# Two-layer graph convolution with residual and layer norm on one core: ScalarE writes the first layer's bias into the product's PSUM bank

## Chip, cores and metric

One core of one Trainium2 chip. The metric is the device time of one launch in microseconds. The kernel before: median of 3 runs 2735.19 us (2734.47 to 2735.91).

## The reference

100,000 nodes with 256 features (fp32), 12,500 random edges taken in both directions, and a self loop at every node: 125,000 directed edges, sorted by their target. Two layers of the same form, then a residual and a layer norm:

```
sage(x) = l2norm(mean_of_neighbours(x) @ Wl.T + bl + x @ Wr.T)
h   = relu(sage(x))            # W1l, b1l, W1r
y   = sage(h)                  # W2l, b2l, W2r
out = layernorm(x + y)         # over the 256 features, eps 1e-5
```

Most nodes have only their self loop. For them the neighbours' mean is the node's own row, so a layer is `l2norm(x @ (Wl + Wr).T + bl)`. The other nodes ("columns" in the code) are done apart, by gathers.

## The kernel before, in words

**Dense part.** All nodes are taken as if they had only their self loop: 512-node tiles, three tile slots (SLOTS), two 256-node steps a tile, six steps (PAIRS) for one pass over the slots, 391 steps in all. A step u works on 256 nodes as two 128-row halves, so a product fills one PSUM bank (128 x 512 fp32). Both layers' banks are double buffered (ps_z1, ps_z2).

**Order inside a step u.** Each engine runs its instructions in the order in which they are written out, and semaphores tie them together.

- TensorE (step, line 773): layer 1 of u+1 (layer_1, line 740), layer 2 of u (layer_2, line 759; the data are those of step u-1), then the columns' products (products, L300 and L302) and transposes (L282, L284) if the step has them, then the four transposes of h of step u (L792). Each layer is one bf16 matmul of a 128 x 128 ones matrix with the bias split in three bf16 parts (L752), which puts the bias in the bank, and four fp32 matmuls of 256 columns (L755), which the profile lists as eight.
- ScalarE (step, line 886): copy of the transposed h to SBUF (copy_hT, L884), relu with the inverse norm of u (L893), the columns' output (finish, L868), the layer norm's square root (deviation, L853), the columns' transposed copies (L291) and means (mean, L274; the storing DMAs of store_own, L860, follow them), the squares of layer 1 of u+1 and their root (squares_1, L876, L879), the squares of layer 2 and their root (squares_2, L842, L847), the columns' squares (norms, L311, L315).
- VectorE (step, line 1208): the columns' inverse norms (L204, L207), the inverse norm, residual and statistics of layer 2 (residual, L204 to L1186), the normalised output (normalise, L1197), the inverse norm of layer 1 of u+1 (norm_1, L204, L207), the columns' sums (column_sum, L224 to L245), and the preparation of lists and blocks of columns.

In residual, VectorE already writes the second layer's bias into ps_z2 (L1181) in all steps but those of the first two stages; in the first stages the second layer's bias still comes from L752.

**Stages.** After five passes of preparation (30 steps), the edge list is sorted beside the dense steps: a search for eight maxima (L1246) and a replacement (L1254) come once in three steps, on VectorE (84 steps). After some transition steps, 25 blocks of eight columns are done beside six steps each: sums in steps 0, 1, 2, 3, 4 and 5 of a block (SUM), means and transposes in steps 1, 3, 4 and 6 (TURN), products and squares in 2, 4, 5 and 7 (MULTIPLY), outputs in 3, 5, 6 and 8 (FINISH), where a number of 6 or more is the next block's step 0 or later. So on TensorE a step k of the six has: k=0 and k=3 only transposes, k=1 and k=4 products and transposes, k=2 and k=5 only products. Then come plain dense steps to the end of the dense part. SyncE loads and stores the tiles; GpSimd issues the indirect gathers and scatters.

**Second layer of the columns.** A second part of the program (second_layer, from line 1303) gathers rows of h and scatters the results. The change does not touch it.

The loop order that decides when a bank is free, cut to its core:

```
# TensorE                         # ScalarE
layer_1(i, k + 1)                 copy_hT(u); relu(u) -> h_made
layer_2(i, k, ...)                finish; deviation
products; transposes (columns)    copy_transposed; mean; store_own
wait h_made u+1; transposes of h  squares_1(i, k + 1); squares_2(i, k, ...)
                                  norms
```

Of the kernel before, what the change touches and what calls it, by code (L numbers as in the profile page):

```python
# [12 lines left out]
P = 128  # L13
N = 100000
E = 125000
D = 256
# [15 lines left out]
PAIRS = 2 * SLOTS  # L32
# [319 lines left out]
def dense_and_first(nc, stack, v, b):  # L352


    sem, sems, x, out, h_all = v["sem"], v["sems"], v["x"], v["out"], v["h_all"]
    W, ident, bias3, ones3 = v["W"], v["ident"], v["bias3"], v["ones3"]
# [3 lines left out]
    def sb(name, shape, dt=F32):  # L360
        return stack.enter_context(nc.sbuf_tensor(name, shape, dt))

    def pb(name):
# [19 lines left out]
    hT_made, hT_copied, z2_made, z2_squared, z2_normed = map(  # L383
        sem, ("hT_made", "hT_copied", "z2_made", "z2_squared", "z2_normed"))
    bias2 = sb("bias2", [P, 2, D])
    z2_free, bias2_in = sem("z2_free"), sem("bias2_in")
    z1_rooted, z1_step, z2_rooted, z2_step = map(sem, ("z1_rooted", "z1_step", "z2_rooted", "z2_step"))
    y_made, y_stats, y_aggr, y_rooted, y_rstd, o_made = map(
# [140 lines left out]
    def is_tail(i):  # L529
        return isinstance(i, int) and i == TRI  # L530

    with nc.Block() as block:
# [201 lines left out]
        @block.tensor  # L734
        def _(pe):
            pe.wait_ge(ready, 1)
            pe.sem_inc(s["transposed"], CB)
            pe.sem_inc(s["multiplied"], 2)
            pe.wait_ge(ones_ready, 2)
            pe.wait_ge(weights_ready, 1)  # L740
            pe.wait_ge(bias_in, 16 * 2)

            def layer_1(i, k):

                t, j = k // 2, 2 * (k % 2)
                if k % 2 == 0:
                    pe.wait_ge(xT_in[t], 16 * i + 16)
                layer(ps_z1[k % 2], xTt[t][:, j:j + 2], W["w1s_sb"], 0, z1_made)

            def layer(z, aT, w, number, made, seeded=False):  # L750
                if not seeded:
                    te.matmul(z[:], ones3[:], bias3[:, number], start=True, stop=False)  # L752
                for r in range(2):
                    for h in range(H):
                        last = te.matmul(z[:, r, :], aT[:, r, h, :], w[:, h, :], start=False, stop=(r == 1 and h == H - 1),  # L755
                                         skip_group_check=seeded)
                last.then_inc(made, 1)

            def layer_2(i, k, par, seeded=True):

                u = PAIRS * i + k
                pe.wait_ge(hT_copied, u)
                pe.wait_ge(z2_free, u)
                if isinstance(u, int) and u == 1:
                    pe.wait_ge(weights_ready, 2)
                layer(ps_z2[par], hT, W["w2s_sb"], 1, z2_made, seeded)

            def step(i, k, now=None, before=None, early=False, total=None, seeded=2):
                u = PAIRS * i + k
                if k < PAIRS - 1 and not is_tail(i):  # L770
                    layer_1(i, k + 1)
                elif k == PAIRS - 1:
                    layer_1(i + 1, 0)
                delayed(pe, i, k, 1, early, lambda: layer_2(i, k, (k + 1) % 2, bool(seeded) and not (seeded == 1 and k == 0)))
                for block, j in beside(MULTIPLY, k, now, before):
                    col["products"](pe, block, j)
                    col["products"](pe, block, j + 1)
                for block, j in beside(TURN, k, now, before):
                    col["transposes"](pe, block, j)
                    col["transposes"](pe, block, j + 1)  # L780
                if total is not None and k == CARRY:
                    carry_over(pe, total, s, b, v, nc, 0)
                if total is not None and k == CARRY + 3:
                    col["transposes"](pe, total, 0)
                if total is not None and k == CARRY + 4:
                    col["products"](pe, total, 0)
                pe.wait_ge(h_made, u + 1)
                if isinstance(u, int) and u == 0:
                    pe.wait_ge(ident_made, 2)
                for r in range(2):  # L790
                    for h in range(H):
                        last = te.transpose(ps_hT[:, r, h * P:(h + 1) * P],  # L792
                                            ht[k // 2][:, 2 * (k % 2) + r, h * P:(h + 1) * P], ident[:])
                last.then_inc(hT_made, 1)

            def alone(i):
                for j in range(CB):
                    col["transposes"](pe, i, j)
                    col["products"](pe, i, j)

            def prepare(n):
                if n == SPREAD:
                    pe.wait_ge(counted, 1)
                    pe.wait_ge(below_made, 2)
                    te.matmul(spread[:, 0:1], below[:], cnt[:], start=True, stop=True)
                    te.matmul(spread[:, 1:2], onesf[:], cnt[:], start=True, stop=True).then_inc(spread_ready, 1)

            def between(k):
                if k == 2 * PAIRS - 1:
                    pe.wait_ge(diag_ready, 1)  # L810
                    te.matmul(spread, onesf[:], diag[:], start=True, stop=True).then_inc(spread_ready, 1)

            layer_1(0, 0)
            loops(pe, step, lambda: layer_2(TRI, 1, 0), prepare, between=between, alone=alone)

        @block.scalar
        def _(act):
# [8 lines left out]
            for r in range(2):  # L826
                act.dma_start(bias3[0:3, :, r, :],
                              bpart[0:1].rearrange("o t (l n) -> o t l n", l=2)).then_inc(bias_in, 16)

            act.dma_start(bias2[:], bass.AP(v["b2"].tensor, 0, [[0, P], [0, 2], [1, D]])).then_inc(bias2_in, 16)  # L830
            act.sem_inc(s["mean_made"], 2)
            act.sem_inc(s["drained"], 2)
# [29 lines left out]
            def finish(i, j, columns=2):  # L862

                act.wait_ge(s["normed"], CB // 2 * i + j // 2 + 1)
                for n in range(columns):
                    q = CB - 1 - j - n
                    act.wait_ge(s["stored"][q], 16 * i)
                    se.activation(b["col_out"][:, q, :], b["ps_col"][n], ACT.Relu,  # L868
                                  scale=b["col_rn"][:, n:n + 1]).then_inc(s["drained"], 1)
# [16 lines left out]
            def step(i, k, now=None, before=None, early=False, total=None, seeded=2):  # L886
                u = PAIRS * i + k
                delayed(act, i, k, 1, early, lambda: copy_hT(u))
                act.wait_ge(z1_normed, u + 1)
                if k % 2 == 0:  # L890
                    act.wait_ge(h_out[k // 2], 16 * i)
                for r in range(2):
                    last = se.activation(ht[k // 2][:, 2 * (k % 2) + r, :], ps_z1[k % 2][:, r, :], ACT.Relu,  # L893
                                         scale=rn1[:, r:r + 1])
                last.then_inc(h_made, 1)
                for block, j in beside(FINISH, k, now, before):
                    finish(block, j)
                delayed(act, i, k, 3, early, lambda: deviation(i, k, (k + 1) % 2))
                for block, j in beside(MULTIPLY, k, now, before):
                    col["copy_transposed"](act, block, j)  # L900
                    col["copy_transposed"](act, block, j + 1)
                for block, j in beside(TURN, k, now, before):
                    col["mean"](act, block, j)
                    col["mean"](act, block, j + 1)
                    store_own(block, j)
                if total is not None and k == CARRY + 2:
                    col["mean"](act, total, 0)
                    store_own(total, 0, 1)
                if total is not None and k == CARRY + 4:
                    col["copy_transposed"](act, total, 0)  # L910
                if total is not None and k == CARRY + 5:
                    finish(total, 0, 1)
                if k < PAIRS - 1 and not is_tail(i):
                    squares_1(i, k + 1)
                elif k == PAIRS - 1:
                    squares_1(i + 1, 0)
                delayed(act, i, k, 1, early, lambda: squares_2(i, k, (k + 1) % 2))
                for block, j in beside(MULTIPLY, k, now, before):
                    col["norms"](act, block, j)
                if total is not None and k == CARRY + 4:  # L920
                    col["norms"](act, total, 0, 1)
# [732 lines left out]
```

## Time and profile before

| | |
|---|---|
| median of 3 runs | 2735.19 us |
| profiled execution, its own time | 2733.03 us |
| its span, first to last instruction | 2731.3 us |
| busy in the span | PE 2585.6 us (95%), VectorE 2380.4 (87%), ScalarE 2086.9 (76%), GpSimd 1649.8 (60%) |
| mean granted TensorE clock | 0.992 |

A matmul's row in the profile lasts longer than the time to the next matmul's start, since they are pipelined and their ends are modelled; so starts are subtracted here, not durations added. ScalarE's and VectorE's rows overlap by about a tenth of a microsecond when nothing holds the later one back. Some matmul records are missing, the bias matmuls' among them (a gap of their length stands where one is missing).

### The profile page before, as it was taken

Reading aid. Unit: us, or ns where it says so; the run is one execution under the profiler, and the core shown is the slowest. Engines: PE = TensorE matmul, PEld = TensorE weight load, DVE = VectorE, ACT = ScalarE, POOL = GpSimd, SP = SyncE. Lnnn points to the kernel's source line nnn. Section 1 sums busy time; section 2 is a strip of 40 time slices with the busy share of each in tenths; the row PEclk is TensorE's granted clock in tenths of the full one; section 3 lists DMA queues with packets and bytes.
Section 4 is the critical chain, followed back from the end, with each engine's and each line's share of the span. In section 5 each row is a group of like instructions: output and inputs, shape, how many; then the busy total and the mean of one; then the engine's idle time right before and its main releaser. Section 6 shows DMA issues by size and latency. Waiting matters only on the chain. (4 is left out here: it accounts for less than half of the span.)

```text
span 2731.3 us, 63068 instructions
## 1 busy us (share of the span) xinstructions
PE 2585.6 (95%) x13402; PEld 2207.6 (81%) x13561; DVE 2380.4 (87%) x9130; ACT 2086.9 (76%) x7789; POOL 1649.8 (60%) x1718
## 2 busy tenths in 40 slices
PE   7999999999999999999999999999999698888886
PEld 6778888788888888888888888888888577777775
DVE  6989999998888888888888888899999799999996
ACT  5777777777777878877777887888888577777775
POOL 1035555547777777777777773544444167777775
PEclk9999999999999999999999999999999899999998
DMA  6676766777777777777777777777777556666663
GB/s 209 237 247 235 239 234 232 232 268 246 241 241 251 235 240 246 243 238 244 248 243 232 245 244 238 252 263 252 251 266 250 188 185 189 188 189 191 189 189 111
DMA packets 296982, 625.57 MB, mean 229 GB/s; under 512 B 65386, under 2 KB 169833, under 8 KB 296918
## 3 DMA queue, kind: packets, MB, share of 16 engines
q1 hardware_dynamic: 200832, 492.73, 52.4%
q0 software_dynamic: 65760, 104.47, 14.1%
q10 hardware_dynamic: 30326, 27.68, 3.0%
q8 instruction: 21, 0.34, 0.1%
q14 instruction: 43, 0.35, 0.0%
HBM read 339.82 MB, written 288.51 MB: 230 GB/s over the span
## 5 line engine op out<-in xcount | busy, mean ns | idle before, releaser
L755 PE MATMUL ps_z1b<-w1s_sb,xT_tile 128*128 128x256 f32 x1560 | 369.3, 380 | 9.7 <-issue 3.9
L663 POOL DMA_INDIRECT listing<-a_val,a_idx x224 | 218.1, 974 | 265.0 <-DVE a_idx L1252 203.4
L755 PE MATMUL ps_z1a<-w1s_sb,xT_tile 128*128 128x256 f32 x1568 | 372.1, 380 | 3.4 <-DMA xT_tile<-xT 2.0
L755 PE MATMUL ps_z2b<-w2s_sb,hT 128*128 128x256 f32 x1560 | 369.8, 380 | 4.0 <-DVE ps_z2b L1181 2.1
L755 PE MATMUL ps_z2a<-w2s_sb,hT 128*128 128x256 f32 x1568 | 370.8, 380 | 2.6 <-ACT hT L884 1.2
L755 PEld LDWEIGHTS ps_z2b<-w2s_sb,hT 128*128 128x128 f32 x1560 | 297.1, 191 | 47.9 <-ACT hT L884 3.5
L755 PEld LDWEIGHTS ps_z2a<-w2s_sb,hT 128*128 128x128 f32 x1568 | 298.0, 190 | 44.8 <-ACT hT L884 2.2
L755 PEld LDWEIGHTS ps_z1a<-w1s_sb,xT_tile 128*128 128x128 f32 x1568 | 299.4, 191 | 37.8
L755 PEld LDWEIGHTS ps_z1b<-w1s_sb,xT_tile 128*128 128x128 f32 x1560 | 297.0, 190 | 37.4 <-issue 0.3
L1197 DVE TENSOR_SCALAR o_tile<-o_tile,mv,rstd 128x256 f32<-128x256 f32 x782 | 302.0, 428 | 14.4
L1178 DVE BATCH_NORM_STATS2 stats<-o_tile 128x6 f32<-128x256 f32 x782 | 294.4, 418 | 13.4
L311 ACT ACTIVATE col_junk<-ps_col 128x256 bf16<-128x256 f32 x402 | 150.1, 379 | 158.2 <-PE ps_col L302 158.2
L1408 POOL DMA_INDIRECT gathered<-h_all,get_idx x200 | 201.4, 1007 | 112.9 <-DVE get_idx L1581 51.5
L1414 POOL DMA_INDIRECT out<-col_out,put_idx x200 | 211.7, 1059 | 76.7 <-issue 56.8
L691 POOL DMA_INDIRECT gathered<-x,src_i x200 | 196.0, 980 | 102.2 <-PE ps_colT L284 48.5
L678 POOL DMA_INDIRECT got<-edge_records,e_idx x208 | 201.6, 969 | 72.4 <-issue 61.1
L695 POOL DMA_INDIRECT redirect<-slot_i,put_i x200 | 206.9, 1035 | 60.9 <-issue 60.3
L884 ACT COPY hT<-ps_hT 128x512 f32<-128x512 f32 x391 | 223.7, 572 | 25.4 <-issue 13.6
L727 POOL DMA_INDIRECT r_got<-redirect,r_idx x200 | 190.8, 954 | 81.6 <-issue 63.1
L792 PE MATMUL ps_hT<-ident,h_tile 128*128 128x128 f32 x1564 | 236.6, 274 | 3.7 <-ACT h_tile L893 3.5
L693 POOL DMA_INDIRECT own<-x,dst_i x200 | 195.0, 975 | 62.3 <-issue 55.9
L282 PE MATMUL ps_colT<-ident,mean 128*128 128x128 f32 x804 | 161.2, 283 | 75.4 <-ACT mean L274 75.3
(214 smaller groups left out, 6700.6 us busy)
## 6 DMA issues: line engine op xcount, KB each, us to landing
xT_tile<-xT SPq DMA_DIRECT2D x195, 512.0 KB, 5.1
x_tile<-x SPq DMA_DIRECT2D x195, 512.0 KB
h_all<-h_tile SPq DMA_DIRECT2D x195, 512.0 KB, 5.8
out<-o_tile SPq DMA_DIRECT2D x195, 512.0 KB, 2.9
self_x<-own ACTq DMA_DIRECT2D x201, 128.0 KB
h_all<-col_out SPq DMA_DIRECT2D x201, 128.0 KB
own<-h_all SPq DMA_DIRECT2D x201, 128.0 KB
x_own<-self_x SPq DMA_DIRECT2D x201, 128.0 KB
```

Source lines behind the costliest of these rows:

```text
L663: nc.gpsimd.indirect_dma_start(listed_at, bass.IndirectOffsetOnAxis(a_idx[n][:, q:q + 1], 0), a_val[n][:, q:q + 1], None, bounds_check=P * ...
L678: nc.gpsimd.indirect_dma_start(got[:, q, :], None, v["recs"], bass.IndirectOffsetOnAxis(v["e_idx"][:, q:q + 1], 0)).then_inc(rec_got, 16)
L691: nc.gpsimd.indirect_dma_start(b["gathered"][:, q, 0:D], None, x, bass.IndirectOffsetOnAxis(v["src_i"][:, q:q + 1], 0)).then_inc(s["gather ...
L693: nc.gpsimd.indirect_dma_start(b["own"][:, q, 0:D], None, x, bass.IndirectOffsetOnAxis(v["dst_i"][:, q:q + 1], 0)).then_inc(s["own"][q], 16)
L695: nc.gpsimd.indirect_dma_start(v["redirect"], bass.IndirectOffsetOnAxis(v["put_i"][:, q:q + 1], 0), v["slot_i"][:, q:q + 1], None, bounds_ ...
L755: last = te.matmul(z[:, r, :], aT[:, r, h, :], w[:, h, :], start=False, stop=(r == 1 and h == H - 1), skip_group_check=seeded)
L792: last = te.transpose(ps_hT[:, r, h * P:(h + 1) * P], ht[k // 2][:, 2 * (k % 2) + r, h * P:(h + 1) * P], ident[:])
L884: se.copy(hT[:].rearrange("p r h c -> p (r h c)"), ps_hT[:].rearrange("p r c -> p (r c)")).then_inc(hT_copied, 1)
L1178: last = ve.bn_stats(stats[:, r, :], ot[t][:, j + r, :])
L1197: last = ve.tensor_scalar(ot[t][:, j + r, :], ot[t][:, j + r, :], mv[:, par, r, 0:1], rstd[:, r:r + 1], ALU.subtract, ALU.mult)
L1408: nc.gpsimd.indirect_dma_start(b["gathered"][:, q, 0:D], None, table, bass.IndirectOffsetOnAxis(get_idx[j // HB][:, q % HB:q % HB + 1], 0) ...
L1414: nc.gpsimd.indirect_dma_start(out, bass.IndirectOffsetOnAxis(put_idx[j // HB][:, q % HB:q % HB + 1], 0), b["col_out"][:, q, :], None, bou ...
```

## The change

Layer 1's bias is no longer put in the bank by TensorE. ScalarE copies it from a tile in SBUF (bias1, the bias in all partitions, twice side by side) into the bank whose relu of this step has just been made, after the columns' means and ahead of the squares of layer 1. TensorE waits for that copy before it adds its four matmuls onto it; the copy that layer 1 of step u+1 waits for is that of step u-1. The first two products keep their bias matmul. bias1 comes by one DMA on ScalarE's queue at the start, ahead of that of bias2.

```diff
@@ setup
     bias2 = sb("bias2", [P, 2, D])
+    bias1 = sb("bias1", [P, 2, D])
+    z1_seeded, bias1_in = sem("z1_seeded"), sem("bias1_in")
@@ TensorE, layer_1
-                layer(ps_z1[k % 2], xTt[t][:, j:j + 2], W["w1s_sb"], 0, z1_made)
+                first = isinstance(i, int) and i == 0 and k < 2
+                if not first:
+                    pe.wait_ge(z1_seeded, PAIRS * i + k - 1)
+                layer(ps_z1[k % 2], xTt[t][:, j:j + 2], W["w1s_sb"], 0, z1_made, not first)
@@ ScalarE, start
+            act.dma_start(bias1[:], bass.AP(v["b1"].tensor, 0, [[0, P], [0, 2], [1, D]])).then_inc(bias1_in, 16)
             act.dma_start(bias2[:], bass.AP(v["b2"].tensor, 0, [[0, P], [0, 2], [1, D]])).then_inc(bias2_in, 16)
@@ ScalarE, step, behind the means
+                if isinstance(u, int) and u == 0:
+                    act.wait_ge(bias1_in, 16)
+                act.wait_ge(h_made, u + 1)
+                se.copy(ps_z1[k % 2][:], bias1[:]).then_inc(z1_seeded, 1)
                 if k < PAIRS - 1 and not is_tail(i):
                     squares_1(i, k + 1)
```

## Rows read from the trace of the kernel before

**Rows 1.** Busy time by stage: us, then busy us (xinstructions) per engine, PEclk, DMA share, GB/s.

```profile
165.00:538.00 373.00, 366.48 (x1809) 305.81 (x1837) 339.85 (x1221) 284.41 (x1171) 214.00 (x220) 1.00 0.71 238
...
1699.00:2123.00 424.00, 421.57 (x2134) 371.80 (x2168) 384.29 (x1431) 350.98 (x1442) 201.28 (x251) 1.00 0.75 256
```

**Rows 2.** TensorE's timeline in the last dense stage: start us, us, engine line op.

```profile
2057.17 0.60 PE L792 MATMUL ps_hT<-ident,h_tile 128*128 128x128 f32 x4
2057.61 0.38 PE L752 MATMUL ps_z1a<-bias,ones 128*128 128x512 bf16 x1
2057.82 1.89 PE L755 MATMUL ps_z1a<-w1s_sb,xT_tile 128*128 128x256 f32 x8
...
2061.28 0.60 PE L792 MATMUL ps_hT<-ident,h_tile 128*128 128x128 f32 x4
```

**Rows 3.** Groups of instructions by line, whole span: xcount | busy us, mean ns | idle before.

```profile
L884 ACT COPY hT<-ps_hT 128x512 f32<-128x512 f32 x391 | 223.7, 572 | 25.4 <-issue 13.6 <-PE ps_hT L792 11.6
...
L274 ACT ACTIVATE mean<-sum,inv 128x256 f32<-128x256 f32 x402 | 183.5, 512 | 22.9 <-DMA x_own<-self_x 17.6 <-DVE inv L245 5.4
...
L1181 DVE COPY ps_z2a<-bias 128x512 f32<-128x512 f32 x140 | 94.7, 677 | 0.0
```

**Rows 4.** ScalarE's timeline in the last dense stage.

```profile
2056.52 0.20 ACT L879 ACTIVATE rt<-ss 128x2 f32<-128x2 f32 x1
2057.37 0.38 ACT L842 ACTIVATE junk<-ps_z2b 128x256 bf16<-128x256 f32 x1 [0.65 <-PE ps_z2b L755]
...
2058.24 0.20 ACT L847 ACTIVATE rt<-ss 128x2 f32<-128x2 f32 x1
2058.35 0.57 ACT L884 COPY hT<-ps_hT 128x512 f32<-128x512 f32 x1
2058.82 0.84 ACT L893 ACTIVATE h_tile<-ps_z1b,rn 128x256 f32<-128x256 f32 x2
```

**Rows 5.** VectorE's timeline in the sorting stage: two replacements, three steps apart.

```profile
347.71 1.16 DVE L1254 MATCH_REPLACE8 key<-best,key 128x977 f32<-128x977 f32 x1
...
361.18 1.16 DVE L1254 MATCH_REPLACE8 key<-best,key 128x977 f32<-128x977 f32 x1
```

**Rows 6.** Who waited for whom, ScalarE, 165 to 538 us: us in total, times, longest us.

```profile
ACT h_tile L893 <- DVE rn L207: 71.9, 68, 1.5
```

**Rows 7.** TensorE's timeline over one block of columns.

```profile
1174.31 0.60 PE L792 MATMUL ps_hT<-ident,h_tile 128*128 128x128 f32 x4
...
1192.58 0.28 PE L300 MATMUL ps_col<-bias,ones 128*128 128x256 bf16 x1 [0.27 <-ACT colT L291]
...
1203.63 1.89 PE L755 MATMUL ps_z2b<-w2s_sb,hT 128*128 128x256 f32 x8
...
1217.69 0.60 PE L792 MATMUL ps_hT<-ident,h_tile 128*128 128x128 f32 x4
```

**Rows 8.** ScalarE's timeline over the same block.

```profile
1179.56 0.20 ACT L879 ACTIVATE rt<-ss 128x2 f32<-128x2 f32 x1
...
1190.96 0.84 ACT L868 ACTIVATE col_out<-ps_col,col_rn 128x256 f32<-128x256 f32 x2 [0.81 <-DVE col_rn L207]
...
1199.62 0.92 ACT L274 ACTIVATE mean<-sum,inv 128x256 f32<-128x256 f32 x2
...
1202.37 0.57 ACT L884 COPY hT<-ps_hT 128x512 f32<-128x512 f32 x1
```

**Rows 9.** VectorE's timeline over the same block.

```profile
1179.80 0.17 DVE L204 RECIPROCAL q<-rt 128x2 f32<-128x2 f32 x1
...
1190.76 0.17 DVE L207 TENSOR_SCALAR col_rn<-col_q 128x2 f32<-128x2 f32 x1
1190.83 0.16 DVE L204 RECIPROCAL q<-rt 128x2 f32<-128x2 f32 x1
```

**Rows 10.** VectorE's timeline in the last dense stage.

```profile
2062.26 0.17 DVE L207 TENSOR_SCALAR rn<-q 128x2 f32<-128x2 f32 x1
2062.59 0.17 DVE L204 RECIPROCAL q<-rt 128x2 f32<-128x2 f32 x1 [0.16 <-ACT rt L847]
```

## The prediction

> **What bounds the kernel now.** I read the stages first, then inside one step of each stage the starts on TensorE, ScalarE and VectorE, and looked for the instruction that starts at the moment its input arrives. In the last dense stage and in the sorting stage TensorE is shown busy 98 to 99% of the time and its granted clock is 1.00 [rows 1], but a matmul's row lasts longer than its turn, so that share cannot tell a full TensorE from one with small gaps. The starts can.
>
> *Last dense stage*, 424 us for 102 steps: the transposes of h begin at 2057.17 and again at 2061.28, so a step takes 4.11 us, with nothing between its matmuls [rows 2]. TensorE is the bound. ScalarE waits 0.65 us for the second layer's product in every step [rows 4], VectorE starts the second layer's inverse norm late, when ScalarE's root comes [rows 10].
>
> *Sorting stage*, 84 steps: two replacements three steps apart lie 13.47 us apart [rows 5], so a step takes 4.49 us on average. TensorE's own step there is 4.11 + 0.21 for the second layer's bias matmul, 4.32 us. It is not the bound. ScalarE stands waiting for VectorE's inverse norm in 68 places, 71.9 us in total [rows 6], and VectorE waits for no other engine. VectorE is the bound.
>
> *Columns*, 25 blocks of six steps: one block is 43.38 us (1174.31 to 1217.69) [rows 7]. TensorE's own work is 4.11 a step for the dense part, 0.87 for a pair's transposes and 3.68 for a pair's products, four pairs a block: 6 x 4.11 + 4 x 4.55 = 42.9 us, so here it looks full too. But two chains through the other engines lie at or within a few tenths of its path, and they matter below.
>
> **What the change removes and adds.** *Removed on TensorE:* 389 bias matmuls, 0.21 us each (2057.61 to 2057.82 [rows 2]; 0.22 at other places, I take 0.217): 84 us of TensorE work. That is only worth something where TensorE is the bound. *Added on ScalarE:* 391 copies of 128 x 512 fp32 from SBUF to PSUM, which the trace of ScalarE does not have. The nearest row is its copy of the same shape the other way, 0.57 us long [rows 3], with the next instruction 0.46 us behind its start (2058.35 to 2058.82 [rows 4]). A source in SBUF seems to cost a little: two means from SBUF take 0.92 us [rows 8], two relus of the same size from PSUM 0.84 [rows 4]. VectorE's copy from SBUF to PSUM, another engine, is 0.68 us [rows 3], which with the same overlap would be a turn of 0.57. I call ScalarE's turn s and take s = 0.49 us, near the nearest row, with ends 0.44 and 0.58.
>
> Those rows say that source and direction change a copy by hundredths of a microsecond. The Trainium skill (ScalarE: Activation LUTs, What ACT_TABLE_LOAD costs) gives an activation with immediate scale and bias as 186 ns and 0.833 ns a column, overlapping by 93 ns. By that figure, an estimate, the seed would be 0.61 us and s 0.52, and the sum below some 1.5 us higher. The same page (Step-by-step: what each stage is for) holds that ScalarE writes to PSUM faster than to SBUF, which would pull s the other way.
>
> *The waits.* ScalarE's wait for its own relu costs nothing: the relu of 2058.82 ends at 2059.66, and the small root of the layer norm stands between it and the seed. TensorE's wait for the seed is met too. In the last stage the seed of step u would end near 2060.4 and the layer that needs it starts behind the transposes of 2061.28; in the sorting and column stages the margin is 0.1 to 0.5 us at the least. Behind the seed on ScalarE stand the squares of layer 1, their root, the squares of layer 2, their root and the next copy of h: all of them move by s. VectorE's norm_1 waits for the first root, its residual for the second, TensorE's layer 2 for the copy. The one new DMA, 256 KB on ScalarE's queue at the start, is issued behind the small bias transfers that the first matmul waits for, and needed only at the first relu, 6 us later: nothing, or some tenths. SyncE's and GpSimd's queues are passed by nothing.
>
> **Sorting stage and what is before it (131 steps).** VectorE is the bound and gets no less work, and its two roots come over 1 us before it asks for them, more than s. Gain nothing; up to 0.5 us in the handful of steps where it did wait for ScalarE. I take 0.5 us gained.
>
> **Last dense stage (102 steps).** Three minima compete. TensorE: 4.11 - 0.217 = 3.89 us. ScalarE: between the root at 2056.52 and the squares at 2057.37 lie 0.85 us, of which 0.11 is needed (root to next instruction, 2058.24 to 2058.35) [rows 4]; it can do a step in 4.11 - 0.74 = 3.37 us, with the seed 3.86. VectorE: from 2062.26 to 2062.59 are 0.33 us [rows 10], where 0.07 is enough when nothing is late (1190.76 to 1190.83 [rows 9]); so it needs 4.11 - 0.26 = 3.85 us in this step, and a few hundredths more in those steps in which its larger operations run long. All three within 0.04 us. I take 3.91 us, a little above the largest since they are not even from step to step. Gain 0.195 x 102 = 19.9 us. With s = 0.58 ScalarE's 3.95 is the bound and the gain is 16; with s = 0.44 it stays 20.
>
> **Columns (24 blocks in steady state).** *First half, products of step 5 to products of step 2.* The products of step 5 end at 1174.31, those of step 2 begin at 1192.58, behind a wait for ScalarE's transposed copy [rows 7]. That copy stands behind the columns' output, which waited 0.81 us for VectorE's norm [rows 8], made at 1190.76 [rows 9]. VectorE ran to it without a pause from 1179.80, where it took up norm_1 right at the end of ScalarE's root (1179.56 + 0.20) [rows 8, 9]. This root is behind the new seed. So this half, now bound by that chain, gets longer by s, and TensorE's saved matmuls there become idle time.
> *Second half, products of step 2 to the end of those of step 5.* In step 3 ScalarE makes the means from 1199.62 (first one ready 1200.1) and TensorE's transposes stand close behind; then seed, four squares and two roots precede the copy of h at 1202.37, ready at 1202.94 [rows 8], and layer 2 of step 4 began at 1203.63 [rows 7]. With the seed it can begin at 1202.94 + 0.06 + s, so the gain to here is 0.63 - s = 0.14 us and not two bias matmuls. In steps 4 and 5 the margins are enough, and one bias matmul (0.217) is saved in full.
> *The block:* s - (0.63 - s) - 0.217 = 2s - 0.85 = +0.13 us. Times 24 = 3.1 us lost. With s = 0.44 it is 0.7, with s = 0.58 it is 7.5.
>
> **The sum.** -19.9 - 0.5 + 3.1 = -17.3 us against the profiled execution's own 2733.03 us: 2715.7. The median of before is 2.2 us above that execution: 2718 us. The second layer of the columns and the end are as before: GpSimd's part of the dense stage ends 40 us ahead of the rest.
>
> **Rivals.**
> 1. *The column stage gives too.* If the squares of step 0 turn out to have more room than the starts suggest (TensorE 99% busy in it speaks for that; the pause-free run of VectorE against), TensorE's 0.217 is saved in 148 steps: 32 us instead of a loss of 3. 2683 us. Were TensorE the bound everywhere it would be 389 x 0.217 = 84 us, 2651 us; the sorting stage's 13.47 us speak against that [rows 5].
> 2. *The bias matmul hid a weight load.* Layer 1's first fp32 weights now load behind a short transpose instead of behind 512 columns. If a tenth of a microsecond then shows, TensorE's step is 3.99: the gain of the last stage is 12 us, the total 2726. For it: no place in the trace has a transpose straight ahead of such a product. Against: the transposes load weights of the same size every 0.11 us.
> 3. *The last stage doesn't give.* Three engines that need 3.85 to 3.89 us each and wait for one another in a ring settle near the old 4.11. Then 0 + 3: 2738 us, or with half the gain 2728.
> 4. *The other side: the write to PSUM is dear.* If s is above 0.64, ScalarE becomes the bound of the last stage (3.37 + s) and each block loses 2s - 0.85; at 0.64 the gain of 10 us there is just eaten by 24 x 0.43. With s = 0.75: gain nothing in the last stage, 24 x 0.65 = 16 us lost: 2751 us. For it: no such write in the trace. Against: 0.57 us for the same shape the other way [rows 3].
> 5. *It doesn't do what it says:* TensorE waits for the seed instead of the matmul. The margins of 0.1 to 0.5 us would have to vanish in the sorting stage, where TensorE has 0.17 us a step to spare: no change there, hence no case of its own.
>
> **How the numbers follow.** Forecast 0.66 (its own range 2711 to 2726), rival 1 0.08, rival 2 0.08, rival 3 0.11 (half of it near no change), rival 4 0.07. The likeliest gives 2718. The range 2705 to 2730 takes in s from 0.44 to 0.58, a column stage that keeps half of TensorE's saving, rival 2 and the half gain of rival 3. A measurement of this kernel can tell 0.2%, 5.5 us, from no change. Faster by more: forecast, rivals 1 and 2 and part of 3, 0.82; within: 0.10; slower: rival 4 and a little, 0.08.
>
> **What would show it.** In the profile after: a seed row of 0.57 to 0.62 us with the squares 0.49 us behind its start; steps of 3.91 us in the last stage with ScalarE's 0.65 us wait all but gone; replacements still 13.47 us apart; a block of 43.4 to 43.6 us, with TensorE waiting about 1 us ahead of the products of step 2 and VectorE waiting about half a microsecond for ScalarE's root in step 0. A block near 42 us, a last-stage step above 4.0, or a seed longer than 0.7 us would prove a step wrong.

## The result, and the profile after

The kernel after takes 2729.14 us (2726.41 to 2733.47, 12 runs), the kernel before 2734.7 us (2733.28 to 2737.32, 12 runs) on the same chips. The ratio is 0.9981, 95% interval 0.9973 to 0.9989: 5.6 us faster, 0.19%, where 17 us were forecast. The time lies in the stated range of 2705 to 2730, the gain is a third of the forecast one and lies at the 0.2% bound, with an interval that reaches to both sides of it; a result within that bound had been given a chance of 0.10. The profiled execution after took 2729.53 us (span 2727.9), the one before 2733.03 us.

The stages of after as windows: the stretch, its us, then busy us (xinstructions) of PE (TensorE's matmuls), PEld (its weight loads), DVE (VectorE), ACT (ScalarE), POOL (GpSimd), the granted clock, the DMA share and GB/s. They answer to [rows 1].

```profile
166.00:541.00 375.00, 353.43 (x1757) 290.39 (x1756) 341.71 (x1224) 325.22 (x1256) 214.60 (x221) 1.00 0.71 237
...
1710.00:2120.00 410.00, 408.27 (x2064) 348.55 (x2063) 378.17 (x1429) 395.09 (x1543) 201.78 (x251) 1.00 0.78 264
```

TensorE's busy share fell where its work was taken and nothing got faster (sorting, 94%, where it had been 98%). In the last stage ScalarE is now busy 395 of 410 us; before, it was 351 of 424.

The seed (ScalarE's copy of the bias into the bank) in the groups by line: count | busy us, mean ns | idle before.

```profile
L922 ACT COPY ps_z1a<-bias 128x512 f32<-128x512 f32 x196 | 118.0, 602 | 2.7 <-issue 0.3
L922 ACT COPY ps_z1b<-bias 128x512 f32<-128x512 f32 x195 | 117.7, 604 | 18.6 <-issue 18.6
```

It takes 0.60 us, 0.03 us more than the copy of the same shape out of PSUM [rows 3].

**Last dense stage.** TensorE's timeline, start us and length, answers to [rows 2]:

```profile
1964.84 0.60 PE L797 MATMUL ps_hT<-ident,h_tile 128*128 128x128 f32 x4
1965.28 1.89 PE L760 MATMUL ps_z1b<-w1s_sb,xT_tile 128*128 128x256 f32 x8
1967.01 1.89 PE L760 MATMUL ps_z2b<-w2s_sb,hT 128*128 128x256 f32 x8
1968.73 0.60 PE L797 MATMUL ps_hT<-ident,h_tile 128*128 128x128 f32 x4
...
1972.66 0.60 PE L797 MATMUL ps_hT<-ident,h_tile 128*128 128x128 f32 x4
1973.10 1.89 PE L760 MATMUL ps_z1b<-w1s_sb,xT_tile 128*128 128x256 f32 x8
1974.98 1.99 PE L760 MATMUL ps_z2b<-w2s_sb,hT 128*128 128x256 f32 x8
1976.81 0.60 PE L797 MATMUL ps_hT<-ident,h_tile 128*128 128x128 f32 x4
```

The first step takes 1968.73 - 1964.84 = 3.89 us, just what TensorE needs. Not all do: the step from 1972.66 to 1976.81, at the edge of a loop's turn, takes 4.15 us. In it layer 2 starts 1.88 us behind layer 1 instead of 1.73, and its own turn is 1.83 us. Over 96 steps (288 to 384, starts of the transposes) the mean is 3.98 us, against 4.12 before.

ScalarE's timeline in that stage, for [rows 4]:

```profile
1965.13 0.20 ACT L885 ACTIVATE rt<-ss 128x2 f32<-128x2 f32 x1
1965.24 0.37 ACT L848 ACTIVATE junk<-ps_z2a 128x256 bf16<-128x256 f32 x1
...
1971.59 0.60 ACT L922 COPY ps_z1b<-bias 128x512 f32<-128x512 f32 x1
1972.10 0.39 ACT L882 ACTIVATE junk<-ps_z1a 128x256 bf16<-128x256 f32 x1
...
1974.34 0.59 ACT L890 COPY hT<-ps_hT 128x512 f32<-128x512 f32 x1 [0.19 <-issue]
```

The 0.65 us that ScalarE waited for the second layer's product is gone: its squares follow the root after 0.11 us. The 0.19 us ahead of the copy of h, which nothing shown in the trace released ("issue"), come once in a loop's turn. They are not new: from 1740 to 2115 us the kernel before has 15 such stretches, 2.6 us in all, and this one 15 with 2.9. But now there is no wait left that hides them: this copy ends at 1974.93, and layer 2, which needs it, starts at 1974.98. VectorE's timeline, for [rows 10], shows such a stretch too:

```profile
1970.39 0.17 DVE L207 TENSOR_SCALAR rn<-q 128x2 f32<-128x2 f32 x1
1970.47 0.16 DVE L204 RECIPROCAL q<-rt 128x2 f32<-128x2 f32 x1
...
1974.20 0.17 DVE L207 TENSOR_SCALAR rn<-q 128x2 f32<-128x2 f32 x1
1974.67 0.17 DVE L204 RECIPROCAL q<-rt 128x2 f32<-128x2 f32 x1 [0.30 <-issue]
```

In the first pair VectorE goes straight on, 0.08 us from start to start: ScalarE's root no longer makes it wait. The 0.30 us in the second pair come about once in a loop's turn. Before, VectorE was waiting for ScalarE's root there, and none of its waits from 1740 to 2115 us is put down to "issue".

**Sorting stage.** VectorE's timeline, for [rows 5]:

```profile
349.31 1.16 DVE L1264 MATCH_REPLACE8 key<-best,key 128x977 f32<-128x977 f32 x1
...
362.79 1.16 DVE L1264 MATCH_REPLACE8 key<-best,key 128x977 f32<-128x977 f32 x1
```

13.48 us for three steps, against 13.47.

**A block of columns.** TensorE's timeline, for [rows 7]; this block runs from the transposes of h at 1180.40 to those at 1224.16, 43.76 us (43.74 in the mean of the stage's blocks) against 43.38.

```profile
1187.90 1.99 PE L760 MATMUL ps_z2a<-w2s_sb,hT 128*128 128x256 f32 x8
1189.74 0.27 PE L300 MATMUL ps_col<-bias,ones 128*128 128x256 bf16 x1
...
1199.27 0.28 PE L300 MATMUL ps_col<-bias,ones 128*128 128x256 bf16 x1 [0.93 <-ACT colT L291]
...
1208.26 1.89 PE L760 MATMUL ps_z1b<-w1s_sb,xT_tile 128*128 128x256 f32 x8
1210.21 1.99 PE L760 MATMUL ps_z2b<-w2s_sb,hT 128*128 128x256 f32 x8
1212.05 0.27 PE L300 MATMUL ps_col<-bias,ones 128*128 128x256 bf16 x1
...
1224.16 0.60 PE L797 MATMUL ps_hT<-ident,h_tile 128*128 128x128 f32 x4
```

The wait ahead of the products of step 2 has grown from 0.27 to 0.93 us. In steps 1 and 4 the second layer begins late, and then takes 1.84 us to the next matmul (1187.90 to 1189.74, 1210.21 to 1212.05) instead of the 1.73 of 1965.28 to 1967.01 above. ScalarE's timeline of the same block, for [rows 8]:

```profile
1184.80 0.62 ACT L922 COPY ps_z1a<-bias 128x512 f32<-128x512 f32 x1
1185.32 0.41 ACT L882 ACTIVATE junk<-ps_z1b 128x256 bf16<-128x256 f32 x1
...
1186.21 0.20 ACT L885 ACTIVATE rt<-ss 128x2 f32<-128x2 f32 x1
...
1197.65 0.84 ACT L874 ACTIVATE col_out<-ps_col,col_rn 128x256 f32<-128x256 f32 x2 [0.80 <-DVE col_rn L207]
...
1209.59 0.57 ACT L890 COPY hT<-ps_hT 128x512 f32<-128x512 f32 x1
```

The seed's turn is 1185.32 - 1184.80 = 0.52 us. Its copy of h of step 4 ends at 1210.16, and the layer that needs it begins at 1210.21. VectorE's timeline, for [rows 9]:

```profile
1186.45 0.17 DVE L204 RECIPROCAL q<-rt 128x2 f32<-128x2 f32 x1 [0.56 <-ACT rt L885]
...
1197.44 0.17 DVE L207 TENSOR_SCALAR col_rn<-col_q 128x2 f32<-128x2 f32 x1
```

VectorE now waits 0.56 us for the first root in step 0, where it took it up at once.

**Where the time went**, between starts of transposes of h in the two traces:

| stretch | before | after | change | forecast |
|---|---|---|---|---|
| start to step 132 | 617.02 | 618.87 | +1.85 | -0.5 |
| steps 132 to 282 (columns) | 1082.61 | 1091.51 | +8.9 | +3.1 |
| steps 282 to 390 (last stage) | 450.16 | 436.08 | -14.1 | -19.9 |

Together -3.35 us, and the profiled executions differ by 3.5. Of the 1.85 us, 1.04 stand before the first transposes of h (22.23 and 23.27 us after the span's start). This start came at 22.0 to 24.2 us in kernels that have no early seed at all, so I put none of it down to the change. The other 0.81 us are no clearer: from the first transposes to step 132 the kernel before takes 594.8 us, the one after 595.6, and those without an early seed 594.7 to 596.2.

### The profile page after: what moved, and what is told of

The parts are those of the page before. It is cut to its first block and busy times, and to the rows that moved or that the text cites. A ratio compares the mean times of both kernels' runs of the same rounds, so it can differ in the third digit from the quotient of the medians.

```text
span 2727.9 us, 62981 instructions
## 1 busy us (share of the span) xinstructions
PE 2546.7 (93%) x13172; PEld 2124.6 (78%) x13172; DVE 2372.0 (87%) x9130; ACT 2274.7 (83%) x8180; POOL 1640.4 (60%) x1718
## 5 line engine op out<-in xcount | busy, mean ns | idle before, releaser
L760 PE MATMUL ps_z2b<-w2s_sb,hT 128*128 128x256 f32 x1560 | 376.3, 384 | 6.2 <-ACT hT L890 2.8
L760 PEld LDWEIGHTS ps_z2b<-w2s_sb,hT 128*128 128x128 f32 x1560 | 289.0, 190 | 68.6 <-ACT hT L890 28.2
L760 PEld LDWEIGHTS ps_z1a<-w1s_sb,xT_tile 128*128 128x128 f32 x1568 | 283.6, 191 | 37.8 <-DMA xT_tile<-xT 3.7
L760 PEld LDWEIGHTS ps_z1b<-w1s_sb,xT_tile 128*128 128x128 f32 x1560 | 283.0, 191 | 36.5 <-issue 4.0
L890 ACT COPY hT<-ps_hT 128x512 f32<-128x512 f32 x391 | 223.7, 572 | 23.4 <-issue 14.1
L797 PEld LDWEIGHTS ps_hT<-ident,h_tile 128*128 128x128 f32 x1564 | 191.9, 141 | 32.6 <-ACT h_tile L899 4.1
```

The source lines that it names most:

```text
L797: last = te.transpose(ps_hT[:, r, h * P:(h + 1) * P], ht[k // 2][:, 2 * (k % 2) + r, h * P:(h + 1) * P], ident[:])
L890: se.copy(hT[:].rearrange("p r h c -> p (r h c)"), ps_hT[:].rearrange("p r c -> p (r c)")).then_inc(hT_copied, 1)
```

## The experiments

Every kernel was timed beside the kernel before on its chip. A policy says in which steps of which stage ScalarE seeds the bank. In the others TensorE keeps its bias matmul and ScalarE only raises the semaphore; the bias transfer is issued behind the first squares:

```diff
-                if isinstance(u, int) and u == 0:
-                    act.wait_ge(bias1_in, 16)
-                act.wait_ge(h_made, u + 1)
-                se.copy(ps_z1[k % 2][:], bias1[:]).then_inc(z1_seeded, 1)
+                if z1[1]:
+                    if once_in[0]:
+                        act.wait_ge(bias1_in, 16)
+                        once_in[0] = False
+                    act.wait_ge(h_made, u + 1)
+                    se.copy(ps_z1[k % 2][:], bias1[:]).then_inc(z1_seeded, 1)
+                else:
+                    act.sem_inc(z1_seeded, 1)
```

What the traces of all of them show, in us; "first half" is from the products of step 5 to those of step 2, "second half" the rest of the block; k1 and k4 are the steps that hold the second layer with the late copy:

| kernel | ratio (95%) | block | first half | second half | k1, k4 | last stage, mean step |
|---|---|---|---|---|---|---|
| before | 1 | 43.37 | 18.28 | 25.09 | 8.66, 8.66 | 4.12 |
| after | 0.9981 (0.9973 to 0.9989) | 43.74 | 18.86 | 24.88 | 8.77, 8.77 | 3.98 |
| last_only | 0.9949 (0.9936 to 0.9963) | 43.40 | 18.32 | 25.09 | 8.66, 8.66 | 3.96 |
| cols24_last | 0.9912 (0.9897 to 0.9927) | 43.08 | 18.32 | 24.76 | 8.66, 8.66 | 3.96 |
| both | 1.0056 (1.004 to 1.0071) | 43.96 | 18.87 | 25.09 | 8.77, 8.66 | 4.14 |
| no_bias | 0.9897 (0.9882 to 0.9913) | 42.83 | 18.29 | 24.54 | 8.44, 8.44 | 3.96 |
| cols_no0 | 0.9913 (0.9897 to 0.993) | 43.11 | 18.24 | 24.88 | 8.66, 8.77 | 3.97 |
| cols_no03 | 0.992 (0.9903 to 0.9936) | 43.02 | 18.28 | 24.75 | 8.66, 8.66 | 3.96 |
| last_noz2 | 0.9925 (0.9908 to 0.9941) | 43.40 | 18.31 | 25.09 | 8.66, 8.66 | 3.92 |

**last_only**: seeds in the last dense stage alone (and in the one step ahead of it).

```diff
+Z1 = {'early': (), 'sorting': (), 'between': (), 'columns': (), 'drain': (5,), 'last': (0, 1, 2, 3, 4, 5)}
```

> Seeds on ScalarE only in the last dense stage (102 steps and the step ahead of it); everywhere else the bias matmul as before, and the bias transfer is issued behind the first squares. Theory (the change pays only where TensorE is the bound; the seeds ahead of it cost 9 us in the column stage and the extra transfer and seeds some 2 us before it): everything up to the last stage as before, steps of 3.89 to 3.95 us in the last stage, 2720 us, 14 us under the kernel before. Rival (the last stage's gain is tied to TensorE's slower arrival in it, or the loss of the column stage comes from elsewhere than the seeds): the column block stays above 43.6 us, 2728 us.

2720.41 us (2717.48 to 2721.03). From step 282 to step 390 it takes 434.71 us, 15.4 less than before, and the block is as before. The last stage's part of the change is worth nearly three times the whole change; the columns give the rest back. The expected 2 us ahead of the columns did not come back: start to step 132 takes 618.8 us here too.

**cols24_last**: seeds in the last stage, in the transition steps, and in the columns only in steps 2 and 4, in which the chain of neither half runs through ScalarE's squares and roots.

```diff
+Z1 = {'early': (), 'sorting': (), 'between': (0, 1, 2, 3, 4), 'columns': (2, 4), 'drain': (0, 1, 2, 3, 4, 5), 'last': (0, 1, 2, 3, 4, 5)}
```

> As last_only, and seeds also in steps 2 and 4 of each block of columns, where ScalarE stands waiting for TensorE's products afterwards, and in the transition steps. Theory (a seed costs only where ScalarE's next root or copy is awaited): the block falls from 43.37 to 42.97 us, that is 0.18 at the transposes of step 3 and 0.22 in step 5, 24 x 0.40 = 9.6 us more than last_only: 2711 us. Rival (any seed in a block lengthens it by about its half microsecond on ScalarE): block 43.9 us and above, 2734 us.

2709.56 us (2709.41 to 2712.59), faster than either kernel. TensorE's timeline in the column stage:

```profile
1195.81 0.60 PE L804 MATMUL ps_hT<-ident,h_tile 128*128 128x128 f32 x4
1196.25 1.89 PE L767 MATMUL ps_z1a<-w1s_sb,xT_tile 128*128 128x256 f32 x8
...
1200.68 0.60 PE L804 MATMUL ps_hT<-ident,h_tile 128*128 128x128 f32 x4
1201.11 0.38 PE L764 MATMUL ps_z1b<-bias,ones 128*128 128x512 bf16 x1
```

The matmul is gone behind the transposes of 1195.81 and still there behind those of 1200.68. The block is 0.29 us shorter than before's and 0.66 us shorter than after's, but not the expected 0.40 shorter: from the transposes of step 2 to those of step 3 it gives 0.12 us where 0.18 were expected, in step 5 0.21, and the first half is 0.04 longer, as it is in last_only without any seed in a block.

**both**: the seeds and waits of after, and TensorE's bias matmul kept, so that only what the change adds is left. The matmul is issued with `start=True`, so it overwrites the seed.

```diff
-                layer(ps_z1[k % 2], xTt[t][:, j:j + 2], W["w1s_sb"], 0, z1_made, not first)
+                layer(ps_z1[k % 2], xTt[t][:, j:j + 2], W["w1s_sb"], 0, z1_made)
```

> The seed is made and waited for in every step, but TensorE keeps its bias matmul, which overwrites it: ScalarE's cost alone, without TensorE's saving. Theory: the first half of a block (products of step 5 to products of step 2) grows by 0.55 to 0.6 us as in the changed kernel, the second half by nothing, block 43.9 to 44.0 us; the last stage stays at 4.11 us a step, the sorting stage at 13.47 us for three; start 1 us later: 2750 us. Rival (TensorE's matmuls are what is slow after the change, the seed is harmless): block 43.4 us, 2736 us.

2749.8 us (2746.75 to 2750.72), 15.6 us slower than before's runs beside it. The block is 0.59 us longer, all of it in the first half (18.87, just as in after): the second half has room for the seed while TensorE is as slow as before. 24 x 0.59 = 14.2 us is nearly the whole loss. The last stage's mean step is 0.02 us longer, all by a single step of 7.28 us; its other steps stay at 4.11. The waits of TensorE in the column stage (total us, times, longest us), in this kernel:

```profile
PE ps_col L300 <- ACT colT L291: 17.6, 24, 0.9
```

and in the one after:

```profile
PE ps_col L300 <- ACT colT L291: 22.7, 25, 1.1
```

Once a block in both, ahead of the products of step 2: with the matmul gone, TensorE waits longer for the same copy, and the half stays as long.

**no_bias**: what the change removes, alone. Layer 1's bias is left out, as matmul and as seed, in all tiles but the last, so the kernel computes something else and is read for its time only. The edit against after, its core:

```diff
-                if not first:
-                    pe.wait_ge(z1_seeded, PAIRS * i + k - 1)
-                layer(ps_z1[k % 2], xTt[t][:, j:j + 2], W["w1s_sb"], 0, z1_made, not first)
+                layer(ps_z1[k % 2], xTt[t][:, j:j + 2], W["w1s_sb"], 0, z1_made, not is_tail(i), not is_tail(i))
...
-                if isinstance(u, int) and u == 0:
-                    act.wait_ge(bias1_in, 16)
-                act.wait_ge(h_made, u + 1)
-                se.copy(ps_z1[k % 2][:], bias1[:]).then_inc(z1_seeded, 1)
...
-                        last = te.matmul(z[:, r, :], aT[:, r, h, :], w[:, h, :], start=False, stop=(r == 1 and h == H - 1),
-                                         skip_group_check=seeded)
+                        last = te.matmul(z[:, r, :], aT[:, r, h, :], w[:, h, :], start=plain and r == 0 and h == 0,
+                                         stop=(r == 1 and h == H - 1), skip_group_check=seeded)
```

> Layer 1's bias is left out altogether (neither matmul nor seed, but for the last tile): TensorE's saving alone. Theory (two chains through VectorE and ScalarE lie beside TensorE's): the first half of a block stays at 18.3 us, the second half falls from 25.1 to 24.5, block 42.8 us; the last stage 3.90 to 3.92 us a step, the sorting stage unchanged: 2700 us. Rival (TensorE is the bound of the column stage): block 42.1 us, 2683 us. Rival 2 (bound everywhere): 2651 us.

2705.33 us (2703.76 to 2706.63), a block of 42.83 us. The first half stays at 18.29 although TensorE has lost 0.217 us in each of its steps: it is bound by the other engines' chain. The second half gives 0.55 us. And in the last stage the step is 3.96 us, no better than with the seed: the expected 3.90 to 3.92, and with them 2700 us, were missed. ScalarE's waits there, 1740 to 2100 us, in no_bias:

```profile
ACT h_tile L895 <- DVE rn L207: 28.1, 61, 1.1
```

ScalarE stands idle for VectorE's inverse norm and is not what holds the step in this kernel.

**cols_no0** and **cols_no03**: seeds in all of the column stage's steps but 0, and but 0 and 3.

```diff
+Z1 = {'early': (), 'sorting': (), 'between': (), 'columns': (1, 2, 3, 4, 5), 'drain': (0, 1, 2, 3, 4, 5), 'last': (0, 1, 2, 3, 4, 5)}
...
+Z1 = {'early': (), 'sorting': (), 'between': (), 'columns': (1, 2, 4, 5), 'drain': (0, 1, 2, 3, 4, 5), 'last': (0, 1, 2, 3, 4, 5)}
```

> Seeds in the last stage and in all steps of a block of columns but step 0, none before the columns. Theory (the root of step 0 starts VectorE's unbroken run to the columns' norm of step 2): taking the one seed of step 0 away brings the first half of a block back from 18.86 to 18.3 us, the second half stays at the changed kernel's 24.88: block 43.2 us, 2715 us. Rival (the first half is lengthened by TensorE's restart behind waits or by the seeds of steps 1 and 2): first half 18.7 us or more, block 43.6, 2725 us.

> As cols_no0, and no seed in step 3 either, so seeds in steps 1, 2, 4 and 5. Theory (seeds of steps 1 and 5 are hidden behind ScalarE's wait for products and save TensorE nothing that shows; that of step 3 costs 0.1 to 0.2 us because the next copy of h comes late and TensorE then restarts with an open weight load): block 43.05 to 43.1 us, like the kernel with seeds in steps 2 and 4, 2712 us. Rival (each seed on ScalarE counts): block 43.3 us or more.

2711.04 us (2709.08 to 2713.77) and 2711.55 us (2710.16 to 2713.38). Without the one seed of step 0 the first half is back at 18.24 us and step 1 at 8.66, while step 4 keeps its 8.77: the seeds of the other five steps don't make the first half longer, the one of step 0 does. Without the seed of step 3 too, step 4 is back at 8.66, though it has its bias matmul again. The two times can't be told apart; 24 x 0.09 us = 2.2 us is what the blocks differ by.

**last_noz2**: last_only, with VectorE's copy of the second layer's bias into its bank left out of the last stage; nothing else puts that bias in, so this kernel too computes something else there. The edit, its core:

```diff
-                step(i, k)
+                step(i, k, seeded=3, z1=z1('last', k))
...
-                if seeded:
+                if seeded and seeded != 3:
                     ve.tensor_copy(ps_z2[par][:], bias2[:]).then_inc(z2_free, 1)
```

> As last_only, and in the last stage the second layer's bias is left out, so VectorE's copy of 0.59 us a step is gone there and ScalarE's seed stays. Theory (the last stage ran at 3.96 us a step instead of 3.91 because VectorE, without pause at 3.89 plus its longer steps, is its bound, as the kernel without any first bias shows with the same 3.96): steps of 3.90 to 3.92 us, 2716 us. Rival (ScalarE's packed queue with the seed is the bound): 3.95 us and 2720 us, as last_only.

2714.97 us (2710.7 to 2715.25). The mean step is 3.92 us: most are 3.89, TensorE's own, the one at a loop's turn is 3.93, and two odd ones take 4.60 and 4.71. VectorE's timeline in the last stage:

```profile
1962.41 0.17 DVE L215 TENSOR_SCALAR rn<-q 128x2 f32<-128x2 f32 x1
...
1962.89 0.17 DVE L212 RECIPROCAL q<-rt 128x2 f32<-128x2 f32 x1 [0.31 <-ACT rt L861]
```

It waits for ScalarE again, as before's did [rows 10]; its waits there, 1740 to 2100 us:

```profile
DVE q L212 <- ACT rt L861: 18.4, 67, 0.7
```

So with ScalarE's seed in place and VectorE's copy away, the step falls to within 0.03 us of TensorE's; with ScalarE's seed away and VectorE's copy in place (no_bias) it doesn't. VectorE holds the last stage's step. ScalarE's own rows say the same: from its copy of h to its relu it is 0.47 us in last_noz2, where the relu never waits, and 0.52 us in the mean in last_only, so there it waits 0.05 us a step for VectorE's inverse norm.

## Why the prediction was right and wrong

17.3 us were forecast and 5.6 came. Two terms of the sum failed: the loss in the columns (3.1 us forecast, 8.9 measured) and the gain in the last stage (19.9 forecast, 14.1 measured). That the time lies in the stated range owes nothing to the cases that were named for its upper end: none of them came true.

**Which stage gives and which loses: right.** The sorting stage kept its three steps at 13.5 us with 0.217 us a step taken from TensorE. The last stage gave, the column stage lost. Rival 1 (the columns give too) fell: no_bias, with no seed at all, keeps 42.83 us a block and 2705 us, not the 2683 that 0.217 us in 148 steps would give. Rival 2 (a weight load comes to light) fell where it was put: transposes at 1964.84, product at 1965.28, 0.44 us as before, and a step of 3.89 us. Rival 4 would need s above 0.64. Rival 5 had no case: from 60 us to the end of the dense part, TensorE's waits name the seed once, with 0.7 us.

**The seed's turn: mis-sized.** It was taken as 0.49 us and measured 0.52, inside the ends of 0.44 and 0.58; the row of 0.60 us lies within the 0.57 to 0.62 that were named. The estimate by the figure of the Trainium skill (ScalarE: Activation LUTs, What ACT_TABLE_LOAD costs) was 0.61 and 0.52 us; the trace agrees with it to 0.01 us. Whether ScalarE writes to PSUM faster than to SBUF, as the Trainium skill has it (ScalarE: Activation LUTs, Step-by-step: what each stage is for), these rows don't decide. The seed's 0.60 us and the copy of h's 0.57 differ in their source as well, and a source in SBUF alone goes with 0.04 us more: a mean from SBUF takes 0.51 us, a relu of the same size from PSUM 0.47, both into SBUF.

**The columns: the right chain, the wrong size.** +0.37 us a block instead of +0.13, so 24 x 0.24 = 5.8 us of the miss.
- *First half*, forecast s = 0.49, measured 0.58. The seed's turn is 0.52. Of the remaining 0.06, 0.04 stand in last_only too (18.32 against 18.28), which has no seed in a block but raises the semaphore in every step; the rest I can't place. The chain itself is shown from two sides: both has it with no matmul saved, cols_no0 loses it with one seed. The signs named ahead of the run are there: TensorE's 0.93 us and VectorE's 0.56 us.
- *Second half*, forecast (0.63 - s) + 0.217 = 0.36 us saved, measured 0.21. 0.03 of this is s. Then 0.11 is what the prediction's step left out: it let the second layer of step 4 "begin at 1202.94 + 0.06 + s" and then run as before. It does begin then, behind the copy (1209.59 + 0.57 + 0.05 = 1210.21), but its eight matmuls now take 1.84 us. TensorE's weight loads, in after:

```profile
1210.21 1.59 PEld L760 LDWEIGHTS ps_z2b<-w2s_sb,hT 128*128 128x128 f32 x8 [0.46 <-ACT hT L890]
```

and in before:

```profile
1203.41 1.70 PEld L755 LDWEIGHTS ps_z2b<-w2s_sb,hT 128*128 128x128 f32 x8
```

Before, the first load of the layer ran from 1203.41 beside the product ahead of it, 0.22 us before the layer's first matmul at 1203.63 [rows 7]. After, it starts with that matmul, since the copy it needs is itself the late thing. A load that had been hidden is now in the open. That this is the whole of the 0.11 us is a reading of the two rows; that the 0.11 us comes with the wait is shown, since it goes in step 1 when only step 0's seed is taken out, and in step 4 when step 3's is. This was rival 2's mechanism at another place.

**The last stage: a bound that a single step doesn't show.** A step of 3.91 us was forecast and 3.98 came, so the stage gave 14.1 us instead of 19.9. That is the other 5.8 us of the miss. The failing step is the one that took "3.85 us in this step" for VectorE and added "a few hundredths more": VectorE, put below TensorE's 3.89, is the bound. Its 3.85 was worked out from one step, in which 0.33 us lay between the two starts of [rows 10]. Over 96 steps of the same trace their mean distance is 0.30, so VectorE's own mean step is 3.89. On top of that come the "issue" gaps, 0.04 to 0.05 us a step in after, which cost nothing while VectorE was waiting for ScalarE anyway. That makes 3.94; the 0.02 to 0.04 us to what was measured I can't place. no_bias and last_noz2 show that this is VectorE and not ScalarE. Rival 3 gave half the gain for three engines that wait in a ring; its number (2728) is near by luck. It left the columns' loss at 3 us, and a ring of three isn't the cause, since taking ScalarE's seed out of it (no_bias) changes nothing. ScalarE is close behind, busy 395 of 410 us. The 0.02 us between 3.98 here and last_only's 3.96 is no cost of the seed: this kernel and last_only seed every step of the stage, and the four kernels whose steps of this stage are the same as after's take 3.96 to 3.97.

**The sorting stage and before: nothing, as forecast**; the +1.85 us stands against -0.5 and is not told apart from how the kernels without an early seed vary. Inside it the 84 sorting steps take 376.9 us against 375.1; without seeds there the other kernels take 375.1 to 376.1, and both takes 378.1, so the seeds may cost a microsecond or two there. One trace of each doesn't show it. The three terms make 5.8 + 5.8 + 2.35 = 13.9 us, and -17.3 + 13.9 = -3.4. The timed runs give -5.6, since the profiled execution of before was 1.7 us under the median of its runs and that of after 0.4 us over its own.

## What to carry to other kernels

A matmul taken off TensorE is worth its turn only in the stage, and inside the stage in the steps, where TensorE is the bound; an instruction put in its place on another engine costs its whole turn wherever it stands on a chain of inputs that arrive just in time. So move it step by step: in the column stage the seeds of steps 0 and 3 are the ones that cost, and seeds in steps 2 and 4, in the transition steps and in the last stage give 25 us (0.9%) instead of 5.6. Price a stage's new bound over a whole turn of its loop, since one good step hides the long operations and the gap at the loop's edge, and add about a tenth of a microsecond where a group of matmuls is made to wait for the operand that its weight loads read (here the copied h).

## What the runs showed that I had not expected

A layer's product (eight fp32 matmuls of 128 x 256 in the profile) takes 1.73 us behind other matmuls and 1.84 us when it restarts behind a wait for the copied h. ScalarE and VectorE each stand 0.19 to 0.30 us about once in a loop's turn with no releaser in the trace. It costs nothing while another wait covers it; here, TensorE's step there is 4.15 us where its neighbours are 3.89. ScalarE's fp32 copy of 128 x 512 is 0.60 us from SBUF to PSUM and 0.57 us the other way.
